# LSTM sweeps with 16-bit weights without the products of zeros behind the guesses

**Trace summary.** How to read it: one execution, slowest core, us unless ns; L and a number is a source line. 1 busy time by engine, 2 the same in 40 slices (tenths; PEclk the granted TensorE clock), 3 DMA queues, 4 the chain that set the end, 5 groups by cost and what they waited for, 6 DMA issues and landing times.

```text
span 119.6 us, 3691 instructions; the slowest of 8 cores (119.3 to 119.6 us)
## 1 busy us (share of the span) xinstructions
PE 108.5 (91%) x1141; PEld 86.6 (72%) x1141; DVE 108.5 (91%) x425; ACT 98.2 (82%) x440; POOL 33.6 (28%) x89
## 2 busy tenths in 40 slices
PE   4999999999899999999998887889998999999992
PEld 1289889799556689878685544548876999888881
DVE  2899999999999999995789998999999999999883
ACT  4198999989999998985599999999998899764720
POOL 7510100001546554464300000002454444441000
PEclk9999999999999999999999999999999999999999
DMA  2527332313440000000000000000000000000001
GB/s 40 166 84 261 93 96 88 89 25 122 109 90 20 0 5 0 3 8 0 0 0 0 0 5 3 3 0 5 0 0 0 3 5 0 0 0 0 11 0 30
DMA packets 4103, 4.08 MB, mean 34 GB/s; under 512 B 232, under 2 KB 3696, under 8 KB 4080
## 3 DMA queue, kind: packets, MB, share of 16 engines
q1 hardware_dynamic: 3936, 3.74, 10.5%
q10 hardware_dynamic: 144, 0.08, 0.5%
HBM read 3.76 MB, written 0.07 MB: 32 GB/s over the span
## 4 chain that ended last, share of the span: by engine, by line
PE 37%; DVE 24%; ACT 22%; issue 9%; DMA 4%; POOL 1%; DVEq 1%; SPq 0%; ACTq 0%; POOLq 0%
PE ps L1116 37%; DVE g_rough L956 4%; DVE g_h L956 4%; DMA wx_x<-in_wx_x 4%; ACT l_tc L536 3%; ACT l_ifo L546 3%; DVE l_c L769 3%; DVE g_new L932 2%; ACT l_ifo L550 2%; DVE g_d L967 2%; DVE ps L938 2%; ACT g_rz L601 2%; ACT g_rz L604 2%; ACT g_rz L605 2%; ACT l_ifo L549 1%
## 5 line engine op out<-in xcount | busy, mean ns | idle before, releaser
L484 POOL TENSOR_TENSOR l_h<-l_ifo,l_tc 128x128 f32<-128x128 f32 x26 | 12.0, 462 | 26.2 <-ACT l_tc L536 26.2
L536 ACT ACTIVATE l_tc<-l_c 128x128 f32<-128x128 f32 (+1 forms) x52 | 16.6, 319 | 0.6
L1116 PE MATMUL ps<-warm_rhs 128*128 128x256 bf16 (+2 forms) x71 | 14.1, 315 | 1.5 <-POOL warm_rhs L439 1.5
L506 POOL TENSOR_TENSOR g_rh<-g_r,g_h 128x128 f32<-128x128 f32 x24 | 11.1, 462 | 12.3 <-ACT g_r L601 12.3
L1116 PE MATMUL ps<-g_rough,gu_lead 128*128 128x128 f16 x64 | 11.1, 223 | 3.3 <-DVE g_rough L956 1.0
L956 DVE TENSOR_TENSOR_SCAN g_rough<-g_rz,g_rough,g_new 128x128 f16<-128x128 f16 x24 | 11.9, 497 | 0.6 <-ACT g_rz L605 0.3
L546 ACT ACTIVATE l_ifo<-ps 128x384 f16<-128x384 f32 x24 | 11.4, 476 | 0.0
L550 ACT ACTIVATE l_ifo<-ps 128x256 f32<-128x256 f32 x28 | 11.2, 400 | 0.0
L1116 PE MATMUL ps<-g_rh,rest 128*128 128x128 f32 x56 | 11.2, 282 | 0.0
L1116 PEld LDWEIGHTS ps<-g_rough,gu_lead 128*128 128x128 f16 x64 | 5.5, 97 | 7.5 <-DVE g_rough L956 7.1
L1116 PE MATMUL ps<-l_rough,wh_lead 128*128 128x128 f16 x96 | 10.9, 221 | 0.1
(11 more groups left out here) (204 smaller groups left out, 376.3 us busy)
## 6 DMA issues: line engine op xcount, KB each, us to landing
w<-in_W SPq DMA_DIRECT2D x8, 256.0 KB
rest<-in_rest SPq DMA_DIRECT2D x1, 768.0 KB, 5.0
wx_x<-in_wx_x SPq DMA_DIRECT2D x1, 320.0 KB, 3.9
wh<-in_Wh SPq DMA_DIRECT2D x1, 256.0 KB, 2.8
wx_x<-in_wx_x SPq DMA_DIRECT2D x1, 192.0 KB, 4.3
small<-in_small ACTq DMA_DIRECT2D x1, 80.0 KB, 3.6
out<-sums SPq DMA_DIRECT2D x1, 64.0 KB, 1.6
b<-in_b SPq DMA_DIRECT2D x1, 4.0 KB
```

Source lines behind the costliest of these rows:

```text
L484: pool.tensor_tensor(l_h[:, j * CH + 1:(j + 1) * CH + 1], l_ifo[:, j, 2, :], l_tc[:, j, :], ALU.mult).then_inc(l_exact_h_ready, 1)
L506: pool.tensor_tensor(g_rh[k % 2][:, j, :], g_r[:, j, :], states[:, j * CH:(j + 1) * CH], ALU.mult).then_inc(g_exact_rh_ready, 1)
L536: act.activation(tc[:, i, :], l_c[:, i * CH:(i + 1) * CH], ACT.Tanh).then_inc(l_tc_ready, 1)
L1116: return pe.matmul(out_, lhsT, rhs, start=start, stop=True, skip_group_check=True)
```

**Timings so far.**

| what | value |
|---|---|
| time, median of 3 (lowest to highest) | 121.24 us (121.24 to 121.42) |
| the profiled execution's own time | 121.4 us |
| its span, slowest core (all cores) | 119.6 us (119.3 to 119.6) |
| busy share of the span | PE 91%, PEld 72%, DVE 91%, ACT 82%, POOL 28% |
| mean granted TensorE clock, cores 0 to 7 | 1.000, 1.000, 0.999, 0.999, 1.000, 0.998, 0.986, 1.000 |
| granted clock, 30 to 48 us | 1.00 on all cores |
| granted clock, 64 to 68 and 68 to 72 us | 1.00 and 1.00 on seven cores, 0.83 and 0.74 on core 6 |
| products of zeros (128 x 256, bf16) | 60, 0.27 us each |
| product of 128 columns, 16 bits, full clock | 0.22 us, the next starts 0.055 us later |
| the same on core 6 between 67 and 70 us | 0.31 us, the next starts 0.105 us later |
| ACT busy, 30 to 42 us | 12.00 of 12.00 us |

**Computes.**

```python
def step(carry, xz_t):                    # LSTM, per token
    prev_h, prev_c = carry
    z = xz_t + prev_h @ Wh
    ai, af, ao, ag = jnp.split(z, 4, axis=1)
    i, f, o = jax.nn.sigmoid(ai), jax.nn.sigmoid(af), jax.nn.sigmoid(ao)
    g = jnp.tanh(ag)
    next_c = f * prev_c + i * g
    next_h = o * jnp.tanh(next_c)
    return ((next_h, next_c), next_h)
...
x = x + attention(lstm(x, cond))
x = x + ffn(gru(cond, x))
```

**Modification.** Nothing is put behind the guess any more; the guess itself raises `l_guess_ready`. The 60 products of zeros and their 60 weight loads are gone; all else is as it was.

```diff
@@ -42,7 +42,7 @@
 NCH = T // CH
 SPAN = 32
 LAG = 2
-FILL = 3
+FILL = 0
 WIDE = CH + SPAN
 LN_EPS = 1e-5
 NE, HID = 8, 256
```

**Predicted.** ScalarE was taken to bound sweeps 7 to 10 and TensorE sweep 11. Clock costs of 0.2 + 1.0 + 0.3 less 0.4 us saved gave +1.1, softened to +0.9: 122.1 us, 8 times in 10 between 120.7 and 123.5.

**Outcome.** The kernel now needs 2.4% more time.

The change made the kernel slower: 124.47 us (median of 10 executions, 124.16 to 125.04) beside 121.4 us (121.11 to 122.87) for the kernel before on the same chip, a ratio of 1.024 with a 95% interval of 1.020 to 1.028. The range of the prediction ended at 123.5 us.

A forecast was written before the change was run, and what follows sets the result against it.

The forecast's parts named there:

- nothing is gained in sweeps 7 to 10: LSTM sweeps 7 to 10: ScalarE sets the 0.83 us step, so removing the zeros gives nothing there directly.
- the clock falls: LSTM, between 32 and 43 us: most cores' TensorE falls to 1.2 GHz for stretches of a few us.
- sweeps 8 to 10 at the slow clock: Early LSTM sweeps at 1.2 GHz: products end 0.23 us later against 0.18 slack; about 0.05 us per sweep, 0.2 in all.
- The sum for this sweep: LSTM sweep 11: slow steps of 1.37 us cost 1.0 us on a mostly slow core, less 0.4 us of zeros saved.
- The 0.3 us of sweep 12: LSTM sweep 12: its fp32 products at the slow clock may add 0.3 us.
- what the zeros cost: LSTM sweep 11: removal gives back 0.1 to 0.2 us in each of four steps, about 0.5 us, 0.4 in the sum.
- the sum itself: Whole kernel: 0.2 + 1.0 + 0.3, less 0.4 of zeros saved, +1.1 us, softened to +0.9.
- The rival that was named: LSTM: clock holds 2.4 GHz or returns before sweep 11 on all cores; 0.5 us gained, 120.7 us; faster 0.24.

**Why the prediction was right on the side and too small in the size.**

The prediction said slower, 122.1 us with a range to 123.5, because TensorE's clock would fall; measured was 124.47 us beside 121.4.

**The main cause, which the prediction did not have.** The loss is for the most part at the very end of the program and needs neither the missing zeros nor the slow clock. Taking 60 products out takes 120 instructions out of TensorE's stream, and the stream is fetched in pieces of 16 KB, 256 instructions. By the spacing of the fetches, TensorE's last branch was 120 instructions or so behind a border between pieces; the change puts it a few instructions behind one. In the kernel before, the last fetch ahead of the branch had 6 to 8 us; with the change it starts 2.5 to 2.8 us ahead of the branch or, on 5 of the 16 cores profiled in two executions, only 0.9 to 1.0 us after its start. There the branch takes 3.3 to 3.8 us instead of 0.4 to 0.5, and the end of the core's span comes 2.6 to 3.0 us later. By their spans about half of the cores are so (64 of 128 over 16 executions), and each execution has at least one. This is shown by a kernel with the zeros kept but, in sweeps 7 to 10, cut in smaller products, which puts the branch at the same place in its piece as the change does: the clock stayed at 1.00 in the LSTM, the sweeps took what they took before, three branches of eight took 4.0 to 4.2 us, and the kernel was 3.3% slower (2.7 to 4.0%). It has more instructions than the kernel before, and the changed kernel fewer; what the two have in common is the place. The other way round, with the zeros out and 120 waits in their place, so that the branch lay as before, the clock fell just the same, all eight branches in the profile took under 0.5 us, and the kernel was 1.0% slower (0.5 to 1.4%), of which the waits' own price was about 0.5 us. In the profiles of the four kernels with the branch at the old place all 32 branches of TensorE took 0.5 us or less. In those of the four executions at the new place 9 of 32 took 3.3 to 4.2 us, and these are just the nine whose fetch began after the branch.

**Right: nothing is gained in sweeps 7 to 10.** ScalarE was full and stayed full, and a step stayed at 0.83 us.

**Right: the clock falls.** The argument was one core that had fallen at 8 products per us in the GRU, where the changed sweeps have 6. All cores fell to 1.2 GHz, 3.1 to 6.5 us after sweep 7 began, for 6.8 us on one and 10.2 us on the others. It was longer than the "few us" expected.

**Too dear: sweeps 8 to 10 at the slow clock.** Expected were 0.2 us. The four products that ScalarE waits for end 0.21 us later, nearly the 0.23 foreseen, and the slack of 0.18 us before ScalarE's start took nearly all of it; 0.05 to 0.1 us was lost over them.

**Right on the worst core, in part by luck: sweep 11.** A step at 1.2 GHz takes 1.37 us, as worked out from the spacing of the products. The sum for this sweep was 1.0 us of clock less 0.4 us of zeros, 0.6 us net; the core on which the clock came back latest in the profile lost 0.62 us. But the clock cost it 0.8 us (4.63 beside 3.85 where the clock was back) and the zeros gave 0.16, so two errors cancel. That core is the worst of eight: three cores had the clock back before the sweep and gained 0.16 us. The 0.3 us of sweep 12 did not come (3.45 us on that worst core, 3.58 before).

**Too dear: what the zeros cost.** The prediction gave 0.5 us, later 0.4, for the removal in sweep 11, 0.1 to 0.2 us a step; its own two step times, 1.05 us by TensorE and 0.97 by VectorE, give 0.08. Taken from that sweep alone, with waits in their place and the clock full, they gave back 0.1 us of 4.0; with the change, on cores with the clock back in time, 0.16. VectorE was busy for 4.00 of the 4.01 us with the zeros in, so little was to be had.

**The step that failed** is thus the sum itself: its terms were all in the LSTM, and clock and zeros together come to 0.7 us or so of the 3.1, an estimate from the kernel with the waits (1.2 less 0.5). It took the rest of the program as unmoved and so put the end of the program at nothing, where the slow branch cost a core 2.6 to 3.0 us. The work behind sweep 11 did take the time that it took before (67.2 us from the first change of sweep 12 to the last VectorE instruction, before and after), but its code had moved by 120 instructions, nearly half a piece. The rival that was named, 120.7 us with the clock at 2.4 GHz, was wrong on the clock, and most likely on the time too: the kernel with the cut zeros, whose clock did stay full, was at 124.9 us with its branch at the bad place.

**What to carry to other kernels.**

A change that adds or takes instructions on an engine has a second effect that no term of its own rows shows: it moves all code behind it against the borders at which the stream is fetched, and here a taken branch a few instructions behind a border waited 3.3 to 4.2 us on part of the cores. When a measured loss is greater than the rows explain, compare the last useful instruction with the end of the span on the slowest core, look at the branch, and look at the spans of all cores over many executions for a second group; a profile of one execution can miss it. To test it, shift the code with the work kept, and choose filler whose own price has been looked up first: waits at the start cost 0.1 us each here.

**What the hardware showed that was not expected.**

- A taken branch of TensorE took 0.38 to 0.50 us with a fetch begun 2.0 to 8.2 us ahead of it (55 branches), and 3.3 to 4.2 us with the fetch begun 0.9 to 1.3 us after it (9 branches). On the core read closely that fetch took 1 us, and another 1.5 us passed before the next instruction.
- In the row of 136 waits on a semaphore raised long ago, TensorE's sequencer took 0.106 us from one to the next, twice the 0.055 us of a whole 128-column product with its load at 2.4 GHz.
- TensorE at 1.2 GHz cost 0.03 us a sweep in a loop in which ScalarE was full: 3.34 us beside 3.31.
